# Two-part F32R query, key and value, the residual by TensorE, and both stages in one block

### What does this kernel compute?

```python
h = patches @ W.T + b                                  # 768 -> 192
n = layernorm(h); q, k, v = split(n @ W_attn.T)        # 12 heads, two parts of 8
y = (softmax(q1 k1.T) v - lam * softmax(q2 k2.T) v) * (1 - LAMBDA_INIT)
h = h + y @ W_out.T
x = layernorm(h); e = argmax(softmax(x @ gate_w + gate_b - gate_center))
h = h + gelu(x @ w1[e] + b1[e]) @ w2[e] + b2[e]
```

### Which lines change?

- Query, key and value: the weights are split once, at the start, into an upper and a lower F32R part; the normalised rows are split for each tile: ScalarE copies the transposed rows to F32R, TensorE subtracts this copy in PSUM with a negative identity, ScalarE copies what is left. Five jobs of two halves of 288 columns replace the F32 products.
- The residual is added by TensorE with the identity, and ScalarE copies the row out of PSUM, which VectorE did with its addition.
- In TensorE's turn the transposes come first and the output product last. ScalarE's order is new, and the normalised rows are written a turn earlier.
- The patch bias is three BF16 pieces in one product.
- Attention and experts share one block; the first expert's weights are loaded after the table, the second's after the first rows. Two weight splits for the experts come later.

The core of the diff, indentation shortened (the order of ScalarE's turn is that of the added lines):

```diff
+QKV_JOBS = ((0, 0, 0), (1, 0, 0), (0, 0, 1), (0, 1, 2), (1, 1, 2))
...
-SPLIT_IN = {4: (0, 1), 6: (2,), 7: (3,)}
+SPLIT_IN = {4: (0, 1), 10: (2,), 11: (3,)}
+XN_AT = 2
-OUT_AT = 9
-H1_AT = 10
-SCATTER_AT = 20
+OUT_AT = 8
+H1_AT = 9
+SCATTER_AT = 19
...
-for j in range(2):
-    expert = expert_of(sp, c, j)
-    load_part(sp, c, dram, j, expert)
-    load_w2(sp, c, dram, j, expert)
+expert = expert_of(sp, c, 0)
+load_part(sp, c, dram, 0, expert)
+load_w2(sp, c, dram, 0, expert)
...
-    pe.wait_ge(xn_done, t.tile + 1)
-    wait(pe, xt_copied, t.tile)
-    for k in range(ND):
-        mm = nc.tensor.transpose(p_xT[:, k, 0:128], xn[t.two][:, k * KD:(k + 1) * KD], c["ident"][:])
-    mm.then_inc(xt_done, 1)
-t = At(i, u, OUT_AT)
-if t.there:
-    pe.wait_ge(yt_copied, t.tile + 1)
-    wait(pe, h1_done, t.tile)
-    for k in range(2):
-        mm = nc.tensor.matmul(p_o[:, 0:DG], yT[:, k, :], c["WoT"][:, k, :],
-                              start=k == 0, stop=k == 1)
-    mm.then_inc(out_done, 1)
+pe.wait_ge(xn_done, t.tile + 1)
+wait(pe, low_copied, 2 * t.tile)
+for k in range(2):
+    mm = nc.tensor.matmul(p_xT[:, 0, k * 128:(k + 1) * 128], xn[t.two][:, k * 128:(k + 1) * 128],
+                          c["ident"][:], is_transpose=True, start=k == 0, stop=False,
+                          skip_group_check=True)
...
+pe.wait_ge(xt_copied, t.tile + 1)
+nc.tensor.matmul(p_xT[:, 0, :].rearrange("p (x n) -> p x n", x=2), c["neg_ident"][:], xT[:, 0:3:2, :],
+                 start=False, stop=True, skip_group_check=True).then_inc(less_xt_done, 1)
...
-    nc.tensor.matmul(p_qv[:, 0:2 * D].rearrange("p (x f) -> p x f", x=2), xT[:, k, :],
-                     c["WqkvT"][:, k, :].rearrange("p (x f) -> p x f", x=3)[:, 0:3:2, :],
-                     start=k == 0, stop=k == ND - 1)
-wait(pe, qk_done, t.tile)
-for k in range(ND):
-    mm = nc.tensor.matmul(p_k[:, 0:D], xT[:, k, :], c["WqkvT"][:, k, D:2 * D],
-                          start=k == 0, stop=k == ND - 1)
+    pe.wait_ge(low_copied, 2 * (t.tile + 1))
+    wait(pe, qkv_copied, t.tile)
+    wait(pe, qk_done, t.tile)
+    for n, (wp, k, xp) in enumerate(QKV_JOBS):
+        for half in range(2):
+            mm = nc.tensor.matmul(p_qkv[:, half, 0:QKV_HALF], xT[:, xp, :],
+                                  w_qkv[wp][:, k, half * QKV_HALF:(half + 1) * QKV_HALF],
+                                  start=n == 0, stop=n == len(QKV_JOBS) - 1)
+    mm.then_inc(qkv_done, 1)
+t = At(i, u, OUT_AT)
+if t.there:
+    pe.wait_ge(yt_copied, t.tile + 1)
+    wait(pe, h1_done, t.tile)
+    for k in range(2):
+        mm = nc.tensor.matmul(p_o[:, 0:DG], yT[:, k, :], c["WoT"][:, k, :],
+                              start=k == 0, stop=False)
+    mm = nc.tensor.matmul(p_o[:, 0:DG], c["ident"][:], h0_sb[t.u][:], start=False, stop=True)
+    mm.then_inc(out_done, 1)
...
+act.wait_ge(qkv_masked, len(QKV_PIECES))
+nc.scalar.copy(w_qkv[0][:], w_qkv_upper).then_inc(qkv_high, 1)
...
+def step(i, u):
+    t = At(i, u, NORM_AT)
+    if t.there:
+        act.wait_ge(xt_done, t.tile + 1)
+        wait(act, qkv_done, t.tile)
+        nc.scalar.copy(xT[:, 0:3:2, :], p_xT[:, 0, :].rearrange("p (x n) -> p x n", x=2)).then_inc(xt_copied, 1)
...
+    act.wait_ge(patch_done, t.tile + 1)
+    wait(act, h1_done, t.tile - STEPS + 1)
+    wait(act, xn_done, t.tile - STEPS + 1)
+    nc.scalar.copy(h0_sb[t.u][:], p_h[:, 0:DG]).then_inc(h0_done, 1)
+t = At(i, u, NORM_AT)
+if t.there:
+    act.wait_ge(less_xt_done, t.tile + 1)
+    nc.scalar.copy(xT[:, 1, :], p_xT[:, 0, 0:128]).then_inc(low_copied, 1)
+    nc.scalar.copy(xT[KB:128, 2, :], p_xT[KB:128, 0, 128:256]).then_inc(low_copied, 1)
+t = At(i, u, PATCH_AT)
+if t.there:
+    nc.scalar.activation(unread[1][:], p_h[:, 0:D], ACT.Copy, scale=-1.0 / D,
+                         accum_out=neg_mean[:, t.one]).then_inc(mean_done, 1)
+t = At(i, u, H1_AT)
+if t.there:
+    row = rows[t.half][:, t.slot, 0:D]
+    act.wait_ge(out_done, t.tile + 1)
+    wait(act, squares_h_done, t.tile)
+    nc.scalar.activation(unread[0][:], p_o[:, 0:D], ACT.Copy, scale=-1.0 / D, accum_out=neg_mean_h[:])\
+        .then_inc(mean_h_done, 1)
+    wait(act, scattered[t.u], t.i * 16)
+    nc.scalar.copy(rows[t.half][:, t.slot, 0:DG], p_o[:, 0:DG]).then_inc(h1_done, 1)
...
+t = At(i, u, SUM_AT)
+if t.there:
+    act.wait_ge(yt_done, t.tile + 1)
+    wait(act, out_done, t.tile)
+    nc.scalar.copy(yT[:], p_yT[:, :, 0:128]).then_inc(yt_copied, 1)
+t = At(i, u, XN_AT)
+if t.there:
+    act.wait_ge(shift_done, t.pair + 1)
+    wait(act, xt_done, t.tile - 1)
+    nc.scalar.activation(xn[t.two][:, 0:128], h0_sb[t.u][:, 0:128], ACT.Identity, bias=shift[:, t.one],
+                         scale=rstd[:, t.one])
+    nc.scalar.activation(xn[t.two][:, 128:D + KB].rearrange("p (x f) -> p x f", x=2),
+                         h0_sb[t.u][:, 128:D].unsqueeze(1).broadcast_to([128, 2, KB]), ACT.Identity,
+                         bias=shift[:, t.one], scale=rstd[:, t.one]).then_inc(xn_done, 1)
+t = At(i, u, QKV_AT)
+if t.there:
+    act.wait_ge(qkv_done, t.tile + 1)
+    wait(act, av_done, t.tile - GT + 1)
+    nc.scalar.copy(qv[t.slot][:], p_qkv[:, :, 0:D]).then_inc(qkv_copied, 1)
...
-k = p_k[:, 0:D].rearrange("p (h f) -> p h f", h=HEADS).unsqueeze(1)
-nc.vector.tensor_tensor(qk_prod[:].rearrange("p (h k f) -> p h k f", h=HEADS, k=HEADS),
-                        q.broadcast_to([128, HEADS, HEADS, DV]),
-                        k.broadcast_to([128, HEADS, HEADS, DV]), ALU.mult).then_inc(qk_done, 1)
-nc.vector.tensor_tensor(rows[t.half][:, t.slot, 0:DG], p_o[:, 0:DG], h0_sb[t.u][:],
-                        ALU.add).then_inc(h1_done, 1)
+k = p_qkv[:, :, D:QKV_HALF].unsqueeze(1).broadcast_to([128, HEADS, 2, KD])
+nc.vector.tensor_tensor(qk_prod[:], q.broadcast_to([128, HEADS, HEADS, DV]), k,
+                        ALU.mult).then_inc(qk_done, 1)
...
+dve.wait_ge(c["qkv_loaded"], 48)
+for at, was, n in QKV_PIECES:
+    nc.vector.tensor_scalar(w_qkv_upper[:, :, at:at + n].bitcast(I32),
+                            c["Wqkv"][:, :, was:was + n].bitcast(I32), UPPER, None,
+                            ALU.bitwise_and).then_inc(qkv_masked, 1)
+dve.wait_ge(qkv_masked, len(QKV_PIECES))
+for at, was, n in QKV_PIECES:
+    nc.vector.tensor_tensor(w_qkv[1][:, :, at:at + n], c["Wqkv"][:, :, was:was + n],
...
-with nc.Block() as block:
+for done in scattered:
+    sp.wait_ge(done, 16 * (GROUPS // 2))
+for j in range(2):
+    load_rows(j, first_row_of(sp, c, j))
+expert = expert_of(sp, c, 1)
+load_part(sp, c, dram, 1, expert)
+load_w2(sp, c, dram, 1, expert)
...
-"bias": sb("bias", [1, DG]),
-"one_row": sb("one_row", [1, 128]),
-"WqkvT": sb("WqkvT", [KD, ND, 3 * D]),
+"bias": sb("bias", [KD, DG], BF16),
+"one_row": sb("one_row", [KD, 128], BF16),
+"neg_ident": sb("neg_ident", [128, 128], F32R),
+"Wqkv": sb("Wqkv", [128, 2, 3 * D]),
...
-for phase in (lambda sem: prepare(nc, sem, c, a, passed), lambda sem: attend(nc, sem, c, a, dram),
-              lambda sem: experts(nc, sem, c, a, dram, out, passed)):
-    with ExitStack() as stack:
-        phase(in_phase(stack))
+with ExitStack() as stack:
+    prepare(nc, in_phase(stack), c, a, passed)
+with ExitStack() as stack:
+    with nc.Block() as block:
+        scattered = attend(nc, block, in_phase(stack), c, a, dram)
+        experts(nc, block, in_phase(stack), c, a, dram, out, passed, scattered)
```

More of the change, by code:

```diff
@@ L114, in prepare @@
         ones = sb("ones", [128, 128])
+        bias = sb("bias_f", [KD, DG])
+        less = [sb(f"bias_less{i}", [KD, DG]) for i in range(2)]
+        piece = [sb(f"bias_piece{i}", [KD, DG], BF16) for i in range(2)]
+        bias_step, bias_zero = sem("p_bias_step"), sem("p_bias_zero")
         p_mean = ctx.enter_context(nc.psum_tensor("p_mean", [KD, 512], F32))
@@ L134, in _ @@
                 sp.dma_start(c["WT"][:, :, 0:D], a["tok_WT"].rearrange("(k p) h -> p k h", k=KI)).then_inc(loaded, 16)
-                sp.dma_start(c["bias"][:, 0:D], a["tok_b"].unsqueeze(0)).then_inc(loaded, 16)
-                sp.dma_start(c["WqkvT"][:], a["W_attnT"].rearrange("(k p) f -> p k f", k=ND)).then_inc(loaded, 16)
+                sp.dma_start(bias[:, 0:D], a["tok_b"].partition_broadcast(KD)).then_inc(loaded, 16)
+                for dst, src in ((c["Wqkv"][:, 0, :], a["W_attnT"][0:128, :]), (c["Wqkv"][0:KB, 1, :], a["W_attnT"][128:D, :]),
+                                 (c["Wqkv"][KB:128, 1, :], a["W_attnT"][128:D, :])):
+                    sp.dma_start(dst, src).then_inc(c["qkv_loaded"], 16)
                 sp.dma_start(c["WoT"][:, 0, 0:D], a["W_outT"][0:DA, :]).then_inc(loaded, 16)
@@ L167, in _ @@
                 nc.gpsimd.memset(c["one_row"][:], 1.0).then_inc(made, 1)
+                nc.gpsimd.memset(c["bias"][:], 0.0).then_inc(bias_zero, 1)
+                nc.gpsimd.tensor_scalar(c["neg_ident"][:], c["ident"][:], -1.0, None, ALU.mult).then_inc(made, 1)
                 for e in range(E):
@@ L199, in _ @@
                 at += 2 * E
```

(257 more changed lines are left out.)

740 lines of the change are left out of this document (248 added, 492 removed).

### What does the profiler show before the change?

How to read it: one execution, slowest core, us unless ns; L and a number is a source line. 1 busy time by engine, 2 the same in 40 slices (tenths; PEclk the granted TensorE clock), 3 DMA queues, 4 the chain that set the end, 5 groups by cost and what they waited for, 6 DMA issues and landing times. The chain is left out here.

```text
span 1293.5 us, 22968 instructions
## 1 busy us (share of the span) xinstructions
PE 1194.3 (92%) x7336; PEld 1075.4 (83%) x7336; DVE 921.2 (71%) x1346; ACT 529.3 (41%) x1614; POOL 872.8 (67%) x849
## 2 busy tenths in 40 slices
PE   5879999999999999999999987159999999999996
PEld 4668888888888888888888876159999999999995
DVE  2699999999999999999999995134444444444441
ACT  0434445444544454444544442123433343334331
POOL 1166789889898998988889898524444445444542
PEclk9989999999999999999999998669999999999998
DMA  9584020220211202112020000448777777777770
GB/s 293 213 142 165 1 96 24 92 99 14 99 47 68 99 13 99 59 56 99 14 101 14 13 16 14 159 160 264 228 258 250 262 241 256 251 256 245 253 255 11
DMA packets 71998, 171.36 MB, mean 132 GB/s; under 512 B 23727, under 2 KB 45468, under 8 KB 67314
## 3 DMA queue, kind: packets, MB, share of 16 engines
q1 hardware_dynamic: 62034, 150.85, 35.9%
q0 software_dynamic: 9888, 19.54, 4.4%
HBM read 142.42 MB, written 31.68 MB: 135 GB/s over the span
## 5 line engine op out<-in xcount | busy, mean ns | idle before, releaser
L739 POOL TENSOR_TENSOR at_av_prod<-at_weight,at_qv 128x1536 f32<-128x1536 f32 x196 | 438.8, 2259 | 64.2 <-PE at_p_yT L481 63.0
L568 DVE TENSOR_TENSOR at_qk_prod<-at_qv,at_p_k 128x2304 f32<-128x2304 f32 x98 | 250.0, 2551 | 25.6 <-ACT at_qv L540 20.1
L604 DVE TENSOR_REDUCE at_score<-at_qk_prod 128x288 f32<-128x2304 f32 x98 | 249.3, 2544 | 0.1
L926 POOL DMA_INDIRECT out<-experts_y_out,experts_token x108 | 109.6, 1015 | 182.4 <-DVE experts_y_out L973 180.3
L992 ACT ACTIVATE experts_hT<-experts_p_he,w 128x384 f32<-128x384 f32 x216 | 125.7, 582 | 230.8 <-PE experts_p_he L1018 225.0
L426 PE MATMUL at_p_h<-WT,x_sb 128*128 128x196 f32 x1176 | 217.1, 335 | 2.9 <-ACT at_unread L521 2.2
L1031 PE MATMUL experts_p_oe<-w,experts_hT 128*128 128x192 f32 x1296 | 216.6, 326 | 0.0
L481 PE MATMUL at_p_yT<-ident,at_av_prod 128*128 128x128 f32 x1764 | 212.1, 275 | 3.4 <-POOL at_av_prod L739 3.4
L1031 PEld LDWEIGHTS experts_p_oe<-w,experts_hT 128*128 128x128 f32 x1296 | 209.8, 190 | 0.0
L481 PEld LDWEIGHTS at_p_yT<-ident,at_av_prod 128*128 128x128 f32 x1764 | 201.7, 142 | 6.0 <-POOL at_av_prod L739 3.8
L1018 PE MATMUL experts_p_he<-experts_xn_part,w_part 128*128 128x384 f32 x1080 | 200.3, 343 | 1.8 <-DVE experts_xn_part L961 1.8
(11 more groups left out here) (126 smaller groups left out, 1428.5 us busy)
## 6 DMA issues: line engine op xcount, KB each, us to landing
w_part<-w_part SPq DMA_DIRECT2D x36, 1536.0 KB, 6.6
x_sb<-xT SPq DMA_DIRECT2D x84, 448.0 KB, 6.2
w<-w_rows SPq DMA_DIRECT2D x36, 675.0 KB, 3.9
experts_x_in<-rows SPq DMA_DIRECT2D x36, 288.0 KB, 3.3
experts_x_in<-rows SPq DMA_DIRECT2D x36, 103.5 KB, 3.0
w_part<-at_w_high SPq DMA_DIRECT2D x4, 768.0 KB, 4.9
w_part<-w SPq DMA_DIRECT2D x4, 768.0 KB, 6.8
w_rows<-w SPq DMA_DIRECT2D x4, 576.0 KB, 13.8
```

Of the source, the lines that this page charges most:

```text
L568: nc.vector.tensor_tensor(qk_prod[:].rearrange("p (h k f) -> p h k f", h=HEADS, k=HEADS), q.broadcast_to([128, HEADS, HEADS, DV]), k.broad ...
L604: nc.vector.reduce_sum(score[t.parity][:, t.two * HEADS:(t.two + 1) * HEADS] .rearrange("p h k s -> p (h k s)"), qk_prod[:].rearrange("p ( ...
L739: last = nc.gpsimd.tensor_tensor(piece.rearrange("p (k h d) -> p k h d", k=HEADS, h=h1 - h0), w[:, :, h0:h1].broadcast_to(shape), v.unsque ...
L926: nc.gpsimd.indirect_dma_start(out, bass.IndirectOffsetOnAxis(ap=token[u][:, i:i + 1], axis=0), y_out[u][:, i, :], None, bounds_check=N - ...
```

### How fast was the old version?

| | value |
|---|---|
| time, median of 3 runs | 1294.18 us (1293.77 to 1300.01) |
| profiled execution: time, span | 1295.7 us, 1293.5 us |
| TensorE matmul busy | 1194.3 us, 92% |
| VectorE / GpSimd / ScalarE busy | 921.2 / 872.8 / 529.3 us |
| granted TensorE clock, mean | 0.97 |

### What happened to the run time?

New time over old: 0.9647, so faster.

The changed kernel takes 1249.82 us (median of 4 runs, 1248.79 to 1253.03) against 1295.11 us: a ratio of 0.9647, 95% interval 0.9623 to 0.9672. The profiled execution has a span of 1248.1 us (before: 1293.5).

The account below looks back on a forecast made before the run. TensorE was taken to set the attention turn: 98 turns by 0.37 us (0.02 allowed for waits) give 36 us, plus 10 between the stages, so 1294 - 36 - 10, about 1248 us; 8 times in 10 between 1230 and 1268.

Parts of the forecast that it names:

- TensorE saves 0.4 us and sets a turn of 7.2 us, with VectorE just following: Steady attention: TensorE's turn falls from 7.59 to 7.2 us and still sets the pace, VectorE close behind.
- 0.2 had been taken off the sum for overlapping busy times: TensorE's attention turn: terms gave -0.6 us, counted as -0.4 because busy times overlap at their edges.
- The bias, 0.6 to 0.25 us: TensorE's attention turn: the bias product becomes a single BF16 pass, from 0.6 to about 0.25 us.
- Query, key and value, 2.33 to 1.5 us: TensorE's attention turn: F32 products of 2.33 us give way to ten one-pass F32R products, taken as 1.5 us.
- 0.2 for the subtraction: TensorE's attention turn: one added F32R pass of 256 columns, 0.2 us.
- falls to 6.8 us plus its hand-overs: VectorE's attention turn: loses the residual addition of 0.35 us, reaching 6.8 us plus hand-overs, so it just follows TensorE.
- Between the stages, 10 us: Passage from attention to experts: TensorE idles 20 us; with rows behind one expert's weights, about 10 us go.
- The start, counted as even: Kernel start: despite the added split of the weights, no time gained or lost.
- The feared slower end: Attention: output product waits for yT's copy behind six ScalarE instructions; turn 7.85 us, total 1309 us; slower given 0.07.

### Why was the prediction right in its time and not in its steps?

The main cause of the 45 us is that TensorE, which set the turn of the attention stage, got less to do, and the turn fell from 7.63 to 7.10 us and later 7.15: 43 us over the 83 turns from tile 15 on. That was the mechanism predicted. That the sum came so close (46 us forecast, 45.3 measured) was luck in part: TensorE's saving was twice what was counted, two other engines let only two thirds of it through, and the smaller terms missed in both directions.

- **TensorE saves 0.4 us and sets a turn of 7.2 us, with VectorE just following.** TensorE's saving was undersized. With VectorE's subtraction of the scores' maximum and GpSimd's powers of -0.5 in the normalisations left out, TensorE was full (199.12 of 200 us busy) at 6.83 us a turn, 0.80 less than before. What the kernel got was 0.5, because first VectorE (7.10 us, 195.29 of 200 us busy) and then GpSimd (7.15, with no waits) held it. Taking 0.75 us in every second turn from VectorE alone brought only 6 us; taking work from both brought 36. Of the 0.4 us that were missed, 0.2 had been taken off the sum for overlapping busy times; the next two points give the terms that were mis-sized.
- **The bias, 0.6 to 0.25 us.** It fell by more than these 0.35: with the F32 row alone put back TensorE was full again and its turn was 7.40 us, 0.57 over 6.83, and the kernel took 1274.57 us. From start to start the product itself took 0.49 us less; TensorE's weight loads also paused on both sides of the one-row product (below).
- **Query, key and value, 2.33 to 1.5 us, the largest term, less 0.2 for the subtraction.** Oversized: from start to start the fall was 1.95 to 1.41, and the subtraction took 0.20 of it back. With F32 products over 96 and 96 rows TensorE was full at 7.29 us, 0.46 over 6.83 and not 0.63. The kernel then took 1259.18 us, so the two-part form brings 9 us here; VectorE and GpSimd let only 0.18 of the 0.46 us through (7.29 to 7.11). Bias and two-part form, less 0.33 for the identity product, make 0.70 of the 0.80 us; no run separates the last 0.1, and TensorE's new order was never tried alone.
- **VectorE "falls to 6.8 us plus its hand-overs".** Its turn was 7.10 us, 0.3 above that, about half of it idle time between its instructions, and this made VectorE the limit. Putting the addition back there cost 15.5 us (1265.31).
- **Between the stages, 10 us.** It was 6.6: by so much the experts' first product came further ahead than the last scatter did. The rows are now issued 6.1 us after the first weights (795.54 - 789.43) where it was 13.5 (844.97 - 831.51). No run took this part by itself; the marks of the two traces show it.
- **The start, counted as even**, was 3 us later. **The experts' stage**, not counted, gave back 3.3 us (48.7 to 45.4). Of these, 1.07 are its first product, which took 8.27 us against 7.20: after TensorE's idle time between the stages it ran at a granted clock of 0.51 (1.2 of 2.4 GHz) from 808.7 to 815.0 us, where before the change that was so from 857.4 to 860.6 us (0.50) and the rest ran at 0.92. Another 1.45 us are a wait of TensorE for normalised rows.
- **The feared slower end, ScalarE in the way of the output product**, did not come: the output product shows no idle time (0.0 in its group). But it was near. On the kernel before, moving the residual to TensorE and ScalarE alone took 1440.46 us for a wait of that kind, on the row's copy; in the new order that wait is absent.

On which engine limits: the Trainium skill's page "Perfetto Trace Analysis", section "Identifying the Most-Contended Engine", takes the one with the highest occupancy, but judges TensorE by other measures. Here this is only half true: it names VectorE (195.29 of 200 us), but GpSimd, with 189.75 the least busy of the three, held the second half of the stage, which its waits showed and its share did not.

### What carries over to other kernels?

When several engines are nearly as busy as each other (here 189.75 to 195.29 of 200 us after the change), price a relief as the fall to the next engine's turn, and read that engine's turn from its own instructions' starts, hand-overs included, not from its busy share. Look for the engine that waits for nobody. A part that belongs to a gain can lose by itself, as the residual's move did (1440.46 against 1294.47 us): moving work to an engine that works in order is first a question of where in its turn the work stands.

### What did the runs show of the hardware?

- TensorE's weight loads paused on both sides of F32 products over 1 row and over 64 rows, with no wait that the profile shows. Weight loads of the kernel before, 160 to 790 us:

```profile
L428 PEld LDWEIGHTS at_p_h<-bias,one_row 1*128 1x128 f32 x158 | 23.1, 182 | 18.3 <-issue 18.3
...
L435 PEld LDWEIGHTS at_p_xT<-ident,at_xn 128*96 128x96 f32 x164 | 14.0, 126 | 22.9 <-issue 18.3 <-ACT at_xn L501 4.6
```

  The load of the one-row bias and the load after it paused 18.3 / 79 = 0.23 us each, though the bias has no data to wait for. With query, key and value as F32 products over 128 and 64 rows it was 29.2 / 76 = 0.38 us each. Not all of a pause is lost: the turn with 128 and 64 rows was 0.37 us longer than with 96 and 96 (7.66 against 7.29; 1293.6 against 1259.18 us), half of the two pauses. The BF16 bias of 96 rows between products of 128 shows none (idle 0.0 ahead of its weight loads). Why the loads pause is not shown.
- Ten F32R products of 288 columns took 1.41 us, four F32 products of 288 columns (96 rows) 1.94 (505.75 to 507.69): 0.141 against 0.485 us each, a factor of 3.4. The Trainium skill's page "FP8 and Floating Point Precision", section "TensorE Precision Notes", gives four passes for true FP32. Counting an F32R product as one pass, which the section does not state, the trace is somewhat below four.
- An instruction put between two others of VectorE cost less than its time. The addition of 0.35 us, put back behind the product of query and key, made turns of 6.64 us 6.79, 0.15 more, where the product's own reduction comes next, and turns of 7.39 us 7.66, 0.27 more, where a reduction that does not need the product comes next.
